# Two-layer graph attention: a different order of work, other banks and extra TensorE products for the first and the last of 16 graphs

### What is the reference?

```python
# layer 1: graph attention with one head
h = x @ W_fc.T                                    # 32 wide
f1, f2 = h @ a1, h @ a2                           # node terms
s = leaky_relu(f1[:, None] + f2[None, :], 0.2); s = where(adj == 0, -1e9, s)
x1 = layernorm(x + elu(softmax(s) @ x))
# layer 2: eight heads of 32, gated
q, k, v = x1 @ Wq.T, x1 @ Wk.T, x1 @ Wv.T
p = softmax(where(adj != 0, q @ k.T / sqrt(32), -inf))
c = p @ v
gate = sigmoid(concat([c, x1]) @ Wg.T + bg)
out = layernorm(x1 + gate * x1 + (1 - gate) * c)
```

### What was edited?

It touches the first and the last graph alone, by tables of their own. First graph: its mask work comes ahead of the second graph's first node terms on VectorE; the products for q and k of the first heads stand together; the second graph's `turn_f2` and front mask move; ScalarE issues the two constant loads, and two of the four packing DMAs of heads 0 and 1. TensorE makes 14, 18 and 24 products of the identity matrix that nothing reads, in three places of the first graph, and 8 in the last one, behind the gate. Last graph: the second reciprocals go to `ps_s[0]` and the gate to `misc[0]` and `ps_s[1]`, so that the gate's x1 products and one of its `c_t` products stand among the last units; the previous graph's turning and statistics move forward, its last scaling moves back; `gate_parts`, gated sum and turning go by halves; the last scaling is split between VectorE and ScalarE, and the store is split in two.

```diff
...
+FIRST_MASK_Z = (-158, -157, -156, -155)
+FIRST_MASK_BACK = (-160,)
+FIRST_LEAKY = (-155, -153, -153, -153)
+FIRST_BIAS = (-154,)
+FIRST_PROJECT_QK = (-45, -43, -44, -42, -19, -14, -10, -6)
+SECOND_MASK_FRONT = (-228,)
+SECOND_TURN_F2 = (-168,)
+LAST_BUT_ONE_TURN_Y = (242, 243)
+LAST_BUT_ONE_STATS_2 = (246, 250)
+LAST_BUT_ONE_APPLY = (283, 284)
+LAST_ATTEND_V = (54, 55, 55, 55, 104, 104, 104, 104, 118, 122, 129, 129, 140, 140, 140, 140)
+LAST_TURN_RECIP = (102, 139)
+LAST_GATE_X = (112, 120, 133, 141)
+LAST_GATE_C = (122, 142, 143, 144)
+LAST_GATE_PARTS = (150, 182)
+
...
     for n, first in enumerate(table):
         g, rest = divmod(tick - first, PER)
-        if rest == 0 and 0 <= g < graphs:
+        if rest == 0 and 0 <= g < graphs and all(g != own for own, _ in ends):
             yield g, n
+    for g, own in ends:
+        for n, first in enumerate(own):
+            if tick == first + PER * g:
+                yield g, n
 
 
...
+            first, second = 4 * half + q_lo, 4 * half + 2 + k_lo
+            return (qk_pack[part * DK:part * DK + DK, h].bitcast(F32),
+                    stage[j * DK:j * DK + DK, first:second + 1:second - first].bitcast(F32))
+
+        def rows_bank(g, half):
+            return misc[BANK_ROWS[half]] if g < B - 1 or half == 0 else ps_s[0]
+
+        def gate_bank(g, oh):
+            if g < B - 1:
+                return misc[BANK_GATE[oh]]
+            return (misc[BANK_ROWS[0]], ps_s[1])[oh]
+
+        def by_scalar(g, h, part):
+            return g == 0 and h < 2 and part >= 2
 
         @block.sync
         def _(sp):
-            sp.dma_start(fc_in, w_fc).then_inc(consts_in, 16)
-            sp.dma_start(attn_in[:], w_attn).then_inc(consts_in, 16)
...
             def store(g):
-                sp.wait_ge(applied, NT * (g + 1))
                 dst = out[bass.ds(g, 1)].rearrange("g (t p) i -> p (g t) i", p=P)
-                sp.dma_start(dst, y_out[:]).then_inc(stored, 16)
+                if g < B - 1:
+                    sp.wait_ge(applied, NT * (g + 1))
+                    sp.dma_start(dst, y_out[:]).then_inc(stored, 16)
+                else:
+                    sp.wait_ge(applied_back, 2)
+                    sp.dma_start(dst[:, 2:4], y_out[:, 2:4]).then_inc(stored, 16)
+                    sp.wait_ge(applied, NT * g + 2)
+                    sp.dma_start(dst[:, 0:2], y_out[:, 0:2]).then_inc(stored, 16)
...
+
+            def keep_going(n):
+
+                for _ in range(n):
+                    mm(ps_t[0][:, 0:P], ident[:], ident[:], start=True, stop=True)
+
+            pe.wait_ge(ident_in, 16)
+            keep_going(14)
...
+                if g == 0:
+                    keep_going(18)
...
+                if g == B - 1 and half == 1:
+                    pe.wait_ge(s_exp, U * g + U - 1)
...
+                    last = turn(rows_bank(g, half)[:, qt * P:qt * P + P],
...
+                if g == 0 and n == 2 * NT - 1:
+                    keep_going(24)
...
+                if g == B - 1 and n == 0:
+                    pe.wait_ge(rec_copied, 2 * g + 1)
+                elif g == B - 1 and n == 2:
+                    pe.wait_ge(s_exp, U * g + U)
...
+                last = split_mm(gate_bank(g, oh)[:], pairs, start=(kt == 0), stop=False)
...
+                last = mm(gate_bank(g, oh)[:], w_gc[:, kt, oh * P:oh * P + P], c_t[:, kt],
...
+                    if g == B - 1 and oh == 1:
+                        keep_going(8)
...
+            def turn_last_y(g):
+                for kt in range(KT):
+                    pe.wait_ge(y2_done, g + kt + 1)
+                    if kt == 0:
+                        pe.wait_ge(applied, NT * g)
+                    for t in range(NT):
+                        last = turn(misc[BANK_Y[t // 2]][:, t % 2 * H + kt * P:t % 2 * H + kt * P + P],
+                                    summ[:, kt, t * P:t * P + P], ident[:])
+                        if kt == KT - 1 and t % 2 == 1:
+                            last.then_inc(y_turned, 1)
...
+                for g, n in due(AT_ATTEND_V, tick, B, [(B - 1, LAST_ATTEND_V)]):
...
+                for g, n in due(AT_TURN_F2, tick, B, [(1, SECOND_TURN_F2)]):
...
+                for g, half in due(AT_TURN_RECIP, tick, B, [(B - 1, LAST_TURN_RECIP)]):
...
+                for g, n in due(AT_GATE_X, tick, B, [(B - 1, LAST_GATE_X)]):
...
+                for g, n in due(AT_GATE_C, tick, B, [(B - 1, LAST_GATE_C)]):
...
+                for g, m in due(AT_PROJECT_QK, tick, B, [(0, FIRST_PROJECT_QK)]):
...
+                for g, n in due(AT_TURN_Y, tick, B, [(B - 2, LAST_BUT_ONE_TURN_Y)]):
+                    if g < B - 1:
+                        turn_y(g, n)
+                    elif n == 0:
+                        turn_last_y(g)
...
+            def gate_last(g):
+                for oh in range(KT):
+                    dve.wait_ge(tanh_done, 2 * g + oh + 1)
+                    dve.wait_ge(ds_done, 2 * g + 2 * oh + 1)
+                    vec.scalar_tensor_tensor(diff[:, oh], th[:, oh], 3.0, diff[:, oh], ALU.add, ALU.mult).then_inc(u_done, 1)
+                    dve.wait_ge(u_done, g + oh + 1)
+                    dve.wait_ge(ds_done, 2 * g + 2 * oh + 2)
+                    vec.tensor_tensor(summ[:, oh], summ[:, oh], diff[:, oh], ALU.add).then_inc(y2_done, 1)
+
+            def apply_back(g):
+                dve.wait_ge(rstd2, 4 * g + 2)
+                dve.wait_ge(stored, 16 * g)
+                for t in (2, 3):
+                    vec.tensor_scalar(y_out[:, t], misc[BANK_Y[1]][:, t % 2 * H:t % 2 * H + H], mean_var[:, 1, t, 0:1],
+                                      rstd[:, 1, t:t + 1], ALU.subtract, ALU.mult).then_inc(applied_back, 1)
...
+                for g, t in due(AT_MASK_Z, tick, B, [(0, FIRST_MASK_Z)]):
...
+                for g, t in due(AT_LEAKY, tick, B, [(0, FIRST_LEAKY)]):
...
+                    if g < B - 1:
+                        gated(g)
+                    else:
+                        gate_last(g)
+                for g, n in due(AT_MASK_BACK, tick, B, [(0, FIRST_MASK_BACK)]):
...
+                for g, n in due(AT_BIAS, tick, B, [(0, FIRST_BIAS)]):
...
+                for g, n in due(AT_STATS_2, tick, B, [(B - 2, LAST_BUT_ONE_STATS_2)]):
                     stats_2(g, n)
+                    if g == B - 1 and n == 1:
+                        apply_back(g)
...
+            act.dma_start(fc_in, w_fc).then_inc(consts_in, 16)
+            act.dma_start(attn_in[:], w_attn).then_inc(consts_in, 16)
...
+            def pack_first():
+                act.wait_ge(qk_lo, 2)
+                for h in range(NH):
+                    for part in range(PARTS):
+                        if by_scalar(0, h, part):
+                            act.dma_start(*pack_ends(h, part)).then_inc(packed[h], 16)
...
+                for g, n in due(AT_APPLY, tick, B, [(B - 2, LAST_BUT_ONE_APPLY)]):
+                    if g < B - 1 or n == 0:
+                        apply(g, n)
...
+                    if g == 0 and n == 1:
+                        pack_first()
...
+            def last_gate_parts(g, half):
+                pool.wait_ge(c_done, 2 * g + half + 1)
+                pool.wait_ge(y2_done, g)
+                gp.tensor_tensor(diff[:, half], x1_t[:, g % 2, half], c_t[:, half], ALU.subtract).then_inc(ds_done, 1)
+                pool.wait_ge(y_turned, 2 * g)
+                gp.tensor_scalar(summ[:, half], c_t[:, half], 4.0, 0.0, ALU.mult, ALU.add).then_inc(ds_done, 1)
+
+            def gate_parts(g, n):
+                if g == B - 1:
+                    return last_gate_parts(g, n)
...
+                for g, n in due(AT_MASK_FRONT, tick, B, [(1, SECOND_MASK_FRONT)]):
...
+                for g, n in due(AT_GATE_PARTS, tick, B, [(B - 1, LAST_GATE_PARTS)]):
+                    gate_parts(g, n)
...
```

More of the change, by code:

```diff
@@ L92, with due @@
 BANK_Y = (2, 1)
-def due(table, tick, graphs):
+FIRST_MASK_Z = (-158, -157, -156, -155)
[13 more added lines that the diff above has]
+LAST_GATE_PARTS = (150, 182)
+def due(table, tick, graphs, ends=()):
     for n, first in enumerate(table):
         g, rest = divmod(tick - first, PER)
-        if rest == 0 and 0 <= g < graphs:
+        if rest == 0 and 0 <= g < graphs and all(g != own for own, _ in ends):
             yield g, n
+    for g, own in ends:
+        for n, first in enumerate(own):
+            if tick == first + PER * g:
+                yield g, n
 def two_layer_gat(nc, x, adj, w_fc, w_attn, wq_t, wk_t, wv_t, wg_t, bg, eye, out):
@@ L275, in two_layer_gat, with pack_ends @@
         applied = sem("applied")
+        applied_back = sem("applied_back")
         block = ctx.enter_context(nc.Block())
+        def pack_ends(h, part):
+            half, j = h // HPH, h % HPH
+            q_lo, k_lo = part // 2, part % 2
+            first, second = 4 * half + q_lo, 4 * half + 2 + k_lo
[9 more added lines that the diff above has]
+            return g == 0 and h < 2 and part >= 2
         @block.sync
         def _(sp):
```

(91 more changed lines are left out.)

9 lines of the change are left out of this document (removed).

### What did one profiled run look like?

How to read it: one execution, slowest core, us unless ns; L and a number is a source line. 1 busy time by engine, 2 the same in 40 slices (tenths; PEclk the granted TensorE clock), 3 DMA queues, 4 the chain that set the end, 5 groups by cost and what they waited for, 6 DMA issues and landing times. The chain is left out here.

```text
span 985.5 us, 21397 instructions
## 1 busy us (share of the span) xinstructions
PE 928.6 (94%) x6916; PEld 715.4 (73%) x6916; DVE 864.5 (88%) x2365; ACT 788.3 (80%) x1906; POOL 282.8 (29%) x306
## 2 busy tenths in 40 slices
PE   1689999999999999999999999999999999999994
PEld 1566876878777687877768787777878777787662
DVE  5589989899998989999898999989999998988762
ACT  1368887988889798888979888897988889798782
POOL 1312124231512423151242315224231522420202
PEclk9799999999999999999999999999999999999998
DMA  5072803634245363424536242453624245342501
GB/s 182 25 180 57 209 28 87 171 71 125 66 110 146 86 172 69 129 62 111 148 87 172 66 123 70 108 151 87 172 65 125 70 104 134 87 108 65 130 1 44
DMA packets 64061, 103.48 MB, mean 105 GB/s; under 512 B 9264, under 2 KB 27088, under 8 KB 63952
## 3 DMA queue, kind: packets, MB, share of 16 engines
q1 hardware_dynamic: 63952, 102.11, 41.3%
HBM read 26.58 MB, written 8.39 MB: 35 GB/s over the span
## 5 line engine op out<-in xcount | busy, mean ns | idle before, releaser
L833 ACT ACTIVATE probs<-ps_s,s_min 128x512 f32<-128x512 f32 x512 | 360.1, 703 | 112.7 <-DVE s_min L627 100.6
L627 DVE CUSTOM_DVE_ANT_0 ps_s<-ps_s,mask_add 128x512 f32<-128x512 f32 x512 | 354.2, 695 | 61.1 <-PE ps_s L358 58.9
L369 PE MATMUL ps_t<-ident,probs 128*128 128x128 f32 x2048 | 310.1, 274 | 2.1 <-DVE probs_t L617 0.5
L369 PEld LDWEIGHTS ps_t<-ident,probs 128*128 128x128 f32 x2048 | 247.0, 140 | 84.3 <-issue 38.2
L358 PE MATMUL ps_s<-qk_pack 128*128 128x512 f32 x512 | 254.1, 497 | 5.8 <-DMA qk_pack<-stage 3.1
L824 ACT COPY probs_t<-ps_t 128x512 f32<-128x512 f32 x368 | 220.1, 598 | 1.2 <-PE ps_t L369 1.2
L358 PEld LDWEIGHTS ps_s<-qk_pack 128*128 128x128 f32 x512 | 96.5, 189 | 51.3 <-ACT probs L833 25.4
L468 PE MATMUL misc<-x_in,z_t 128*128 128x256 f32 x512 | 127.5, 384 | 0.0
L384 PE MATMUL ps_c<-probs_t,v 128*32 128x256 f32 x2048 | 123.8, 382 | 0.2 <-ACT probs_t L824 0.2
L963 POOL TENSOR_TENSOR diff<-x_t,c_t 128x1024 f32<-128x1024 f32 x16 | 38.0, 2378 | 253.8 <-DVE c_t L635 253.8
L833 ACT ACTIVATION_READ_ACCUMULATOR probs<-ps_s,s_min 128x1 f32 x512 | 107.4, 210 | 0.0
(11 more groups left out here) (78 smaller groups left out, 1384.0 us busy)
## 6 DMA issues: line engine op xcount, KB each, us to landing
qk_pack<-stage SPq DMA_DIRECT2D x512, 128.0 KB, 2.8
adj_in<-adj SPq DMA_DIRECT2D x16, 1024.0 KB, 7.3
x_in<-x SPq DMA_DIRECT2D x16, 512.0 KB, 3.9
out<-y_out SPq DMA_DIRECT2D x16, 512.0 KB, 3.2
probs_t<-wq_t SPq DMA_DIRECT2D x1, 256.0 KB, 6.1
probs_t<-wk_t SPq DMA_DIRECT2D x1, 256.0 KB, 6.4
probs_t<-wv_t SPq DMA_DIRECT2D x1, 256.0 KB, 6.7
probs_t<-wg_t SPq DMA_DIRECT2D x1, 256.0 KB, 5.9
```

The costliest lines, as they stand in the source:

```text
L369: last = turn(ps_t[u % 2][:, kt * P:kt * P + P], probs[:, u % 2, kt * P:kt * P + P], ident[:])
L627: vec.tensor_tensor_reduce(ps_s[u % 2][:], ps_s[u % 2][:], mask_add[:, g % 2, qt], -SCALE, BIG, ALU.add, ALU.min, s_min[:, u:u + 1]).then_ ...
L833: fun(probs[:, u % 2], ps_s[u % 2][:], ACT.Exp, bias=s_min[:, u:u + 1], scale=-1.0, accum_out=s_sum[:, h, qt:qt + 1]).then_inc(s_exp, 1)
```

### What were the times without the change?

| what | value |
|---|---|
| median of 3 runs | 988.21 us (988.05 to 988.6) |
| the profiled execution, its own time | 987.33 us |
| its span in the trace | 985.5 us |
| granted TensorE clock, mean | 0.991 |
| PE busy | 928.6 us (94%) |
| DVE busy | 864.5 us (88%) |
| ACT busy | 788.3 us (80%) |
| POOL busy | 282.8 us (29%) |
| load of a 1 MB adjacency matrix, issue to landing | 7.3 us (median) |
| probabilities copied out by ScalarE (L824), one | 0.60 us |
| one `ps_c` quarter, 32 small products (L384) | 1.86 us |
| `c_t` (L635), one half of the heads | 0.69 us |
| one gate product with `c_t` (L498), two matrix instructions | 0.86 us |
| tanh of one half (L883) | 0.70 us |
| `diff` and `summ` of the last graph (L660, L665), both halves each | 1.24 us each |

### What did the forecast say?

The prediction took the kernel's two ends, before the first scores and after the last probabilities, to be bound by a chain of single steps, not a full engine. 8.5 + 7.9 = 16.4 us won gave 971.8 us, range 967 to 978.

### What happened to the run time?

New time over old: 0.9856, so faster.

The changed kernel takes 974.3 us (median of 4 runs, 973.16 to 974.43) against 988.3 us (988.05 to 988.6) for the kernel before: 14.0 us less, a ratio of 0.9856 with a 95% interval of 0.9839 to 0.9873. The span in the trace fell from 985.5 to 971.4 us. The forecast was 971.8 us with a range of 967 to 978.

What follows compares the result with a forecast made beforehand.

Steps and rivals of the forecast that it cites:

- the early start would reach the end: Whole kernel: 8.5 us won before the first scores, with the middle keeping its work and its pace.
- the masks: Beginning: first graph's masks, no longer behind the second graph's x, can start near 10 us; 5.5 us won.
- the clock: First q and k products: unread products in the idle time ahead hold the upper clock; with products put together, about 2.5 us.
- the packing: Beginning: two of head 0's four packing DMAs, 0.69 us each to issue, issued elsewhere; 1.4 us won.
- work that finds no idle time: Beginning: second graph's work has less idle time to fill, so of 9.4 us won only 8.5 counted.
- The last graph: End: 7 us stay from the prepared gate, and the split scaling gives another 0.9; 7.9 us in the sum.
- the crowded last units: End: units interleaved with gate products and statistics end perhaps 1 us later, so 7 us stay.
- preparing the gate early: End: with the gate prepared, 8.3 us instead of 16.4 remain after the last turned probabilities.
- the 0.9 us of the forecast: End: splitting the last scaling gives another 0.9 us.
- from the last turned probabilities to the last turning of y: End: from near 960 to 976.4 us before; copy through turning then takes 8.3 us instead of 16.4.
- The other side: Rival: unread products and crowded last units delay the chain, middle absorbs the early start; about 991 us, slower 0.015.

### Why was the prediction right within its range, and wrong in several of its terms?

The main cause of the measured 14.0 us: the two ends of the kernel are chains of single steps, and the change shortens both, the first by 8.5 us and the last by 5.5 us, while the 500 units between them keep their pace. The start of each of 512 score products shows it: the ninth starts 8.5 us earlier than before the change and the 509th also 8.5 us earlier; from there to the end it takes 27.3 us instead of 32.8. (A score product is one unit's product of q and k; the spans were 985.5 and 971.4 us.)

**That the early start would reach the end: right.** The forecast counted 8.5 us to be won at the beginning and to last until the end. Nothing in the middle took it up: TensorE was 94% busy and the pace of the units did not change with what stood ahead of them.

**The terms of the early start: the sum came out by luck.** Forecast were 5.5 us for the masks, 2.5 for the clock and 1.4 for the packing, less 0.9 for work that finds no idle time. Two terms were near their size, one had the wrong sign, and a gain that was not forecast stood in for it. What the chain to the first score product shows, step by step, adds to the 8.1 us by which it starts earlier:

| step | before, us | after, us | gain |
|---|---|---|---|
| start to the first masked row | 16.89 | 13.41 | 3.5 |
| to the first exponential | 5.65 | 4.36 | 1.3 |
| to the first scaled row of h | 8.65 | 9.13 | -0.5 |
| to the turning of x1 | 10.90 | 9.30 | 1.6 |
| to the first q and k product | 3.15 | 2.52 | 0.6 |
| to the first packing DMA | 6.71 | 4.40 | 2.3 |
| to the first scores | 4.42 | 5.15 | -0.7 |

- *The masks, forecast 5.5 us.* VectorE began the mask at 10.81 instead of 16.06 us, 5.25 us earlier, but the first exponential came only 4.8 us earlier (the two first steps), and not all of it by the new order: with only that order undone the first exponential came 3.1 us later, the units from the ninth on 2.6 us later, and the kernel took 976.2 instead of 974.3 us. The other 1.7 us came from the loads, which SyncE issued earlier once ScalarE had the constants. The step that failed is that the masks wait for the adjacency alone and could start near 10: the adjacency had landed at 8.55, but the constants now landed behind the load of x (the product that needs them began at 5.20 instead of 2.88, and the node terms ended near 10.8), and 14 unread products of the identity matrix stood in TensorE's order ahead of `turn_f2`, the turning of the node terms, so that the first masked row waited for it until 13.41. With the constants issued by SyncE as before, the adjacency came only at 10.83, but `turn_f2` 2.2 us earlier, and the first masked row started 1.1 us earlier.
- *The unread products and the clock, forecast 2.5 us.* The clock did as forecast: before, TensorE stood idle from 35.1 to 42.1 us, the clock fell to the lower level, 1.2 GHz, at 39.1 and rose again at 49.3, while q and k were made; with the unread products it was at 2.4 GHz there, and the steps from the turning of x1 to the first packing DMA took 2.9 us less. Leaving the 56 products out let the clock fall to 0.62 on average between 30 and 40 us, and these steps took 2.5 us more, which is the forecast size. The Trainium skill, TensorE: Matmul & The Clock Gate, Part 1, says of this clock that "the default state is throttled, and activity releases the throttle"; this trace agrees, with a granted clock of 0.54 between 40 and 50 us, behind TensorE's idle time. What the forecast left out is their price: the first masked row came 1.04 us earlier without them. Without any of the 56 the kernel took 973.99 us against 974.3, so as a whole they are worth nothing that the times can show.
- *The second queue for packing, forecast 1.4 us: wrong.* The interval from the first packing DMA to the first scores grew from 4.42 to 5.15 us, and with all DMAs on SyncE's queue it was 4.42 again. The forecast had priced the issue (0.69 us each) and taken the transfers as free of each other. They were not: the 16 DMA engines were busy for 1.00 of the time between 45 and 47 us, and with two queues a DMA of head 1 went through among those of head 0, 0.79 MB until the first scores instead of 0.62. Head 0's four landed 5.1 us behind the first issue, though the last of them was issued after 0.8 us; with all on SyncE's queue it was issued after 2.0 us, and they landed after 4.4. The eight of heads 0 and 1 took as long either way (7.1 and 6.9 us). The Trainium skill, DMA: Bandwidth & Descriptors, section Issuing engines are not separate DMA queues, says that a second issuing engine saves only the time to initiate; here not even that was won at the first scores. Later units felt little of it: the ninth is 8.5 us ahead with two queues and 8.8 with one.
- *Not forecast: 1.6 us between h and x1.* About half of it is one wait. GpSimd's mask of the second graph, 3.65 us long, used to run just as VectorE wrote the last rows of x1 (two rows before the change, one after it):

```profile
40.48 1.56 DVE L738 TENSOR_SCALAR hx<-ey,mean_var,rstd 128x256 f32<-128x256 f32 x2 [1.10 <-POOL rstd L931]
40.53 3.65 POOL L957 TENSOR_SCALAR mask_add<-adj_in 128x1024 bf16<-128x1024 int32 x1
```

```profile
35.40 0.73 DVE L823 TENSOR_SCALAR hx<-ey,mean_var,rstd 128x256 f32<-128x256 f32 x2 [1.16 <-POOL rstd L1031]
```

  The first of the two operations took 1.24 us and the second, still beside GpSimd's, 0.40; with that mask moved forward both take 0.41. Another 0.6 us is that the second half of h came 3.4 us behind the first instead of 4.0. The Trainium skill, SBUF — State Buffer, section Who interferes with whom, names `tensor_scalar` on VectorE among the operations that can contend with GpSimd; the 1.24 us beside the 0.41 agree with it, the 0.40 shows that not every operation beside GpSimd is held up. No run here moved this mask alone.

**The last graph: forecast 7.9 us, measured 5.5.** Here a term failed by its size. The forecast let the crowded last units end 1 us later; the 512th score product lost 3.2 us. The work put between the last scores is two groups of gate products (0.70 us each), the turning (0.87), a gate product with `c_t` (1.05), and two parts of the products with v (0.57 each): 4.5 us, for which TensorE had little room, as before the change it was idle for only 0.34 of the 3.46 us between the 509th and the 512th score product. With the gate products moved behind the units, the units ended 1.9 us sooner, the gate later, and the kernel took 973.84 us, the same. So preparing the gate early, on which the forecast built, gave 0.8 us at most.

What did shorten the end, as the two traces have it: from the 509th score product to the start of the last `c_t` it takes 13.4 us instead of 14.2, although the units lost 3.2. That is the wait for the bank of the reciprocal rows: before, `c_t` started 3.6 us behind the end of its product with v, because the previous graph's last scaling held that bank until 965.9; now it starts 0.07 us behind it. From the start of `c_t` to the end of the last turning it takes 6.3 us instead of 9.6, since the gate's banks are free, and tanh, the two sums and the turning overlap by halves; from there to the end of the last scaling 4.8 instead of 5.7, since two engines share it, the 0.9 us of the forecast; the store takes 2.9 instead of 3.4, which was not forecast. The previous graph's turning and statistics ahead of the last reciprocals are worth 1.7 us: with only that put back TensorE stood 1.92 us waiting for the reciprocals, and the kernel took 975.35 us. The banks and the halves were not undone one by one: that the bank of the reciprocal rows took the wait away is read from the traces and not shown by a run, and how the 3.3 us behind `c_t` are shared between banks and halves stays open. So does the worth of the 8 unread products behind the gate, which no run left out; on the chain they stand from 961.06 to 962.85, and the first half is turned just as the second half's sum is ready, so that they cost next to nothing there.

In the forecast's terms: from the last turned probabilities to the last turning of y it reckoned with 8.3 us instead of 16.4. The row it took for the last turned probabilities was the last but one (ended at 959.77 us; one more ended at 960.64), so the stretch was 15.8 us long, and it became 9.3.

**The other side, about 991 us:** half of its mechanism was there, since the crowded units and the unread products did delay the chain, by 3.2 and 1.04 us; but they cost far less than the waits that went. The other half was not: the middle did not absorb the early start.

### What carries over to other kernels?

In a pipeline over many equal items, look at the first and the last item by themselves: they are chains, every microsecond cut from the first passes to the end if the middle is full, and the order that suits the middle is seldom theirs. Filling a gap that is none only moves work: before placing work between units, add up what the engine really does in one period. A second DMA queue can put later transfers ahead of those that the chain needs. And a product made to keep the clock up must not stand in order ahead of one that the chain needs.

### What did the runs show of the hardware?

- A load of 0.2 KB (`attn_in`) took 1.7 us to land when it was issued ahead of the large loads on SyncE's queue and 4.0 us from ScalarE's queue beside them; with the constants back on SyncE it was 1.7 us again. Queue and order changed together, so which of the two did it is not shown.
- The lower clock comes in stretches that differ between executions of the same program. Three traces are of kernels that are the same up to the last graph (the changed one, the one with the gate behind the units and the one with the previous graph's turning put back): two had 3.4 us of it among the first units, the third had none. It cost nothing that can be seen there, as the ninth score product started within 0.05 us of the same time in all three.
- Packing DMAs issued from two queues landed at the pace of one: the eight of the first two heads within 7.1 us of the first issue, against 6.9. What changed was the order: head 0's four were complete 0.7 us later.
- The time of a run lies 1.8 to 3.1 us above its span, and that differs between runs of one kernel (971.4 us of span went with 973.16, 971.5 with 974.43). This is one reason why the single parts of the start can't be weighed by time alone.
